# Adding x to the shared expert's output inside the expert stage of a four-layer kernel

## The diff under test

In attention 1, SP no longer loads the rows of the shared y and of x separately, and POOL's addition of the two is gone. SP loads one array of rows (from y) into `xall`, and DVE's first weighted addition takes it from there; the load of tile i is released by that addition for tile i-2 instead of by POOL's addition. In the expert stage, SP loads the 256 rows of x of each shared tile into `y_out` (`load_add`, three steps behind the load of the tile), DVE adds b2 to it (`bias_x`), and DVE's output adds the down product to that instead of to b2. Routed tiles are as before. Two more steps of the routed tiles are written out ahead of the loop on every engine that uses `expert_steps`.

```diff
@@ -1088,7 +1088,6 @@
         xall, xn4, mx, pos, wts, bo_row = (env[n] for n in ("xall", "xn4", "mx", "pos", "wts", "bo_row"))
         KD, VD, wq16, wo, sel, bq16 = (pr[n] for n in ("KD", "VD", "wq16", "wo", "sel", "bq16"))
 
-        y_sh = sb("y_sh", [P, 2, D])
         y_exp = sb("y_exp", [P, 2, 2, D])
         acc = sb("acc", [P, 2, D])
         stat, stat2 = sb("stat", [P, 2, 6]), sb("stat2", [P, 2, 6])
@@ -1114,12 +1113,11 @@
         psW = pb("psW", [P, 512])
 
         ld_x = [sem(f"ld_x{k}") for k in range(2)]
-        ld_y = [sem(f"ld_y{k}") for k in range(2)]
         ld_e = [sem(f"ld_e{k}") for k in range(2)]
-        names = ("shared_added weighed stats_in rstd_in shift_in xn_done xT_ready x_hi x_lo q_ready q_hi q_lo "
+        names = ("weighed stats_in rstd_in shift_in xn_done xT_ready x_hi x_lo q_ready q_hi q_lo "
                  "s_ready top_done m_ready m_copied e_ready exp_done pv_ready inverted o_normal oT_ready o_copied w_ready "
                  "bo_added x_out stats_out rstd_out shift_out xn4_done")
-        (shared_added, weighed, stats_in, rstd_in, shift_in, xn_done, xT_ready, x_hi, x_lo, q_ready, q_hi, q_lo,
+        (weighed, stats_in, rstd_in, shift_in, xn_done, xT_ready, x_hi, x_lo, q_ready, q_hi, q_lo,
          s_ready, top_done, m_ready, m_copied, e_ready, exp_done, pv_ready, inverted, o_normal, oT_ready, o_copied, w_ready,
          bo_added, x_out, stats_out, rstd_out, shift_out, xn4_done) = (sem(n) for n in names.split())
 
@@ -1144,9 +1142,8 @@
 
             def load(i, par):
                 if i >= 2:
-                    sp.wait_ge(shared_added, i - 1)
-                sp.dma_start(xall[:, i, :], d["x1"][i * P:(i + 1) * P, :]).then_inc(ld_x[par], 16)
-                sp.dma_start(y_sh[:, par, :], d["y"][i * P:(i + 1) * P, :]).then_inc(ld_y[par], 16)
+                    sp.wait_ge(weighed, 2 * (i - 2) + 1)
+                sp.dma_start(xall[:, i, :], d["y"][i * P:(i + 1) * P, :]).then_inc(ld_x[par], 16)
 
             def load_late():
                 sp.dma_start(sel[:, :], d["sel"]).then_inc(ps_["late_loaded"], 16)
@@ -1424,13 +1421,6 @@
                         out=y_exp[:, par, k, :], out_offset=None, in_=d["y"][:, :],
                         in_offset=bass.IndirectOffsetOnAxis(ap=pos[:, i, k:k + 1], axis=0)).then_inc(ld_e[par], 16)
 
-            def add_shared(i, par):
-                pool.wait_ge(ld_x[par], turns(i, par))
-                pool.wait_ge(ld_y[par], turns(i, par))
-                if i >= 2:
-                    pool.wait_ge(weighed, (i - 1) * 2)
-                nc.gpsimd.tensor_tensor(acc[:, par, :], xall[:, i, :], y_sh[:, par, :], ALU.add).then_inc(shared_added, 1)
-
             def add_bo(i, par):
                 if i == 0:
                     pool.wait_ge(ps_["late_loaded"], 48)
@@ -1445,7 +1435,7 @@
                     nc.gpsimd.tensor_tensor(dst[:, par, :], src[:, par, 1:2], consts[:, C_POW:C_POW + 1],
                                             ALU.pow).then_inc(done, 1)
                 return body
-            run([(0, gather), (1, add_shared), (4, add_bo), (9, power(mv2, rstd2, stats_out, rstd_out, xn4_done)),
+            run([(0, gather), (4, add_bo), (9, power(mv2, rstd2, stats_out, rstd_out, xn4_done)),
                  (2, power(mv, rstd, stats_in, rstd_in, xn_done))],
                 {4: [mask_low(0)], 11: [mask_low(1)], 19: [mask_low(2)], 27: [mask_low(3)],
                  22: [widen_weights(0)], 24: [widen_weights(1)], 26: [widen_weights(2)]})
@@ -1525,10 +1515,10 @@
                 nc.vector.reciprocal(cs[:, 6:8], cs[:, 4:6])
 
             def weigh_first(i, par):
-                dve.wait_ge(shared_added, i + 1)
+                dve.wait_ge(ld_x[par], turns(i, par))
                 dve.wait_ge(ld_e[par], 2 * turns(i, par))
                 nc.vector.scalar_tensor_tensor(out=acc[:, par, :], in0=y_exp[:, par, 0, :], scalar=wts[:, i, 0:1],
-                                               in1=acc[:, par, :], op0=ALU.mult, op1=ALU.add).then_inc(weighed, 1)
+                                               in1=xall[:, i, :], op0=ALU.mult, op1=ALU.add).then_inc(weighed, 1)
 
             def weigh_second(i, par):
                 dve.wait_ge(weighed, i * 2 + 1)
@@ -1665,6 +1655,7 @@
         ld_b, ld_row = sem("ld_b"), [sem(f"ld_row{k}") for k in range(2)]
         ld_w = [sem(f"ld_w{k}") for k in range(2)]
         st_y = [sem(f"st_y{k}") for k in range(2)]
+        ld_add, biased = [sem(f"ld_add{k}") for k in range(2)], sem("biased")
         scattered = [sem(f"scattered{k}") for k in range(2)]
         idx_done = sem("idx_done")
         route, picked_ready, counts_ready, exp_ready, table_ready = (sem(n) for n in (
@@ -1705,8 +1696,8 @@
             four_steps(eng, FIRST, SHARED, step)
             eng.wait_ge(table_ready, 1)
             routed[0] = True
-            peeled(SHARED, SHARED + 2)
-            four_steps(eng, SHARED + 2, NTILE, step)
+            peeled(SHARED, SHARED + 4)
+            four_steps(eng, SHARED + 4, NTILE, step)
             for t in range(NTILE, NTILE + max(lag for lag, _ in stages)):
                 step(t, t % 4)
         routed = [False]
@@ -1731,12 +1722,20 @@
                 sp.dma_start_transpose(xT[:, four, :].rearrange("p (c t) -> p c t", t=SLOT),
                                        d["xs"][bass.ds(i * SLOT, SLOT), :]).then_inc(ld_x[four], 16)
 
+            def load_add(i, four):
+
+                par = four % 2
+                if past(i, 2):
+                    sp.wait_ge(st_y[par], turns(i - 2, par))
+                sp.dma_start(y_out[:, par, :, :], d["x1"][bass.ds(i * SLOT, SLOT), :].rearrange("(k p) c -> p k c", p=P)
+                             ).then_inc(ld_add[par], 16)
+
             def store(i, four):
                 par = four % 2
                 sp.wait_ge(y_done, i + 1)
                 sp.dma_start(d["y"][bass.ds(i * SLOT, SLOT), :].rearrange("(k p) c -> p k c", p=P), y_out[:, par, :, :]
                              ).then_inc(st_y[par], 16)
-            LAG = 4
+            LAG, ADD = 4, 3
 
             def both(t, four):
                 if not isinstance(t, int) or t < NTILE:
@@ -1752,6 +1751,8 @@
 
             def with_pieces(t, four):
                 both(t, four)
+                if not isinstance(t, int) or t >= ADD:
+                    load_add(t - ADD, (four - ADD) % 4)
                 if past(t, 1):
                     load_pieces(t - 1)
             for t in range(FIRST):
@@ -1762,6 +1763,8 @@
                 sp.wait_ge(scattered[k], NT * 16)
             for t in range(SHARED, SHARED + 4):
                 both(t, t % 4)
+                if t < SHARED + ADD:
+                    load_add(t - ADD, (t - ADD) % 4)
             for k in range(2):
                 sp.wait_ge(w_lo[k], SHARED)
             load_second(sp, d, env)
@@ -1968,14 +1971,31 @@
                     nc.vector.tensor_tensor(h16[:, par, 1, sl], h32[:, u % 2, :], h16[:, par, 0, sl],
                                             ALU.subtract).then_inc(h_split, 1)
 
+            def shared_tile(i):
+
+                return i < SHARED if isinstance(i, int) else not routed[0]
+
+            def bias_x(i, four):
+
+                par = four % 2
+                if not shared_tile(i):
+                    return
+                dve.wait_ge(ld_add[par], turns(i, par))
+                nc.vector.tensor_tensor(y_out[:, par, :, :], y_out[:, par, :, :],
+                                        b2[:, 0:D].unsqueeze(1).to_broadcast([P, 2, D]), ALU.add).then_inc(biased, 1)
+
             def output(i, four):
-                e, par = expert(dve, i), four % 2
+                shared = shared_tile(i)
+                e, par = 0 if shared else expert(dve, i), four % 2
                 dve.wait_ge(y_ready, i + 1)
+                if shared:
+                    dve.wait_ge(biased, i + 1)
                 if past(i, 2):
                     dve.wait_ge(st_y[par], turns(i - 2, par))
                 for r in range(2):
                     last = nc.vector.scalar_tensor_tensor(out=y_out[:, par, r, :], in0=psY[par][:, r * D:(r + 1) * D],
-                                                          scalar=UNSCALE, in1=b2[:, bass.ds(e * D, D)],
+                                                          scalar=UNSCALE,
+                                                          in1=y_out[:, par, r, :] if shared else b2[:, bass.ds(e * D, D)],
                                                           op0=ALU.mult, op1=ALU.add)
                 last.then_inc(y_done, 1)
             def weights_low(t, par):
@@ -1985,7 +2005,7 @@
                     dve.wait_ge(w_hi[k], (t + 1) * 2)
                     nc.vector.tensor_tensor(flatW[:, bass.ds((REST[k] + t) * 2048 + 1024, 1024)], stage[:, k, :],
                                             flatW[:, bass.ds((REST[k] + t) * 2048, 1024)], ALU.subtract).then_inc(w_lo[k], 1)
```

(2 more changed lines are left out.)

## The program it belongs to

```python
x = x + attention_0(layernorm(x), ctx)
# mixture of experts on n = layernorm(x), 8 experts of width 1024, the best 2 of each row
h = relu(einsum('td,edf->tef', n, W1) + b1)
sparse = einsum('te,tef,efd->td', combine, h, W2) + combine @ b2
shared = relu(n @ Ws1 + bs1) @ Ws2 + bs2          # a ninth expert, for every row
x = x + sparse + shared
x = x + attention_1(layernorm(x), ctx)
x = x + quantised_ffn(layernorm(x))
```

## Baseline

| | before |
|---|---|
| time, median of 3 (lowest to highest) | 1204.68 us (1202.07 to 1206.01) |
| the profiled execution's own time | 1198.22 us |
| its span, first to last instruction | 1196.6 us |
| mean granted TensorE clock | 0.958 of full speed |
| PE busy | 1045.4 us (87%) |
| DVE busy | 801.0 us (67%) |
| ACT busy | 573.8 us (48%) |
| POOL busy | 447.1 us (37%) |
| HBM read, written | 56.90 MB, 46.73 MB |

### One profiled run, no edit

One profiled execution on the slowest core, in us unless ns is written; L12 is line 12 of the kernel. 1 busy time (PEld: TensorE's weight loads), 2 busy tenths in 40 slices (PEclk: granted clock), 3 DMA queues, 4 the chain that ended last, 5 costly groups with the idle time before them and its releaser, 6 DMA issues. The chain is left out here.

```text
span 1196.6 us, 30461 instructions
## 1 busy us (share of the span) xinstructions
PE 1045.4 (87%) x9431; PEld 876.7 (73%) x9437; DVE 801.0 (67%) x1923; ACT 573.8 (48%) x1328; POOL 447.1 (37%) x554
## 2 busy tenths in 40 slices
PE   5778888589999899999999999996498998995957
PEld 4556666478888788888888888885387888982324
DVE  3699999487676545544454554444689898855958
ACT  1756667257676433333333333331244654545974
POOL 1467777306656200000000000002865687613757
PEclk9899999799999999999999999999599999997979
DMA  4245554538888442222112222203442426100004
GB/s 159 81 143 170 170 169 130 160 104 254 237 250 242 140 90 53 53 53 52 41 46 53 53 53 53 53 26 108 118 132 69 79 81 145 56 1 1 1 1 141
DMA packets 141374, 120.21 MB, mean 100 GB/s; under 512 B 73184, under 2 KB 129760, under 8 KB 141168
## 3 DMA queue, kind: packets, MB, share of 16 engines
q1 hardware_dynamic: 133104, 95.53, 29.2%
q0 software_dynamic: 7472, 22.20, 5.9%
q10 hardware_dynamic: 720, 1.47, 0.3%
HBM read 56.90 MB, written 46.73 MB: 87 GB/s over the span
## 5 line engine op out<-in xcount | busy, mean ns | idle before, releaser
L1860 ACT ACTIVATE e_h<-e_psH,e_b 128x256 f32<-128x256 f32 x440 | 182.9, 471 | 322.8 <-PE e_psH L1817 225.6
L1817 PE MATMUL e_psH<-eT,W_all 128*128 128x256 f16 x2640 | 301.8, 275 | 15.1 <-PEq L527 6.1
L1833 PE MATMUL e_psY<-W_all,e_h 128*128 (+1 forms) x2640 | 297.0, 273 | 0.0
L1817 PEld LDWEIGHTS e_psH<-eT,W_all 128*128 (+1 forms) x2640 | 260.0, 99 | 48.2 <-issue 12.6
L1833 PEld LDWEIGHTS e_psY<-W_all,e_h 128*128 128x128 f16 x2640 | 258.3, 98 | 29.9
L1392 POOL MEMSET a_top<- 128x256 f32 x1 | 0.3, 312 | 425.6 <-POOLq L1617 425.6
L1968 DVE TENSOR_TENSOR e_h<-e_h 128x512 f16<-128x512 f32 x220 | 152.8, 694 | 7.6
L1966 DVE CAST e_h<-e_h 128x512 f16<-128x512 f32 x220 | 95.1, 432 | 75.7 <-ACT e_h L1860 72.6
L1977 DVE SCALAR_TENSOR_TENSOR e_y_out<-e_psY,e_b 128x256 f32<-128x256 f32 x110 | 41.5, 418 | 132.2 <-PE e_psY L1833 130.6
L1423 POOL DMA_INDIRECT a_y_exp<-y_dram,pos x64 | 62.7, 980 | 62.5 <-DVE xall L1535 52.2
L1794 POOL DMA_INDIRECT xs_dram<-e_rows,e_idx x64 | 74.1, 1157 | 26.4 <-issue 17.1
(11 more groups left out here) (225 smaller groups left out, 1786.5 us busy)
## 6 DMA issues: line engine op xcount, KB each, us to landing
stage<-in_w SPq DMA_DIRECT2D x36, 512.0 KB, 4.2
y_dram<-e_y_out SPq DMA_DIRECT2D x55, 256.0 KB, 2.2
xs_dram<-zero SPq DMA_DIRECT2D x32, 312.0 KB
a_x_in<-in_x SPq DMA_DIRECT2D x32, 128.0 KB, 2.0
a_x_res<-in_x SPq DMA_DIRECT2D x32, 128.0 KB, 2.2
x_dram<-a_x_out SPq DMA_DIRECT2D x32, 128.0 KB, 3.1
xs_dram<-a_xs SPq DMA_DIRECT2D x32, 128.0 KB, 1.7
e_rows<-xs_dram POOLq DMA_DIRECT2D x8, 512.0 KB, 5.2
```

The costliest lines, as they stand in the source:

```text
L1817: last = nc.tensor.matmul(psH[u][:, k * SLOT:(k + 1) * SLOT], flatW[:, bass.ds(e * 4096 + ((m * 2 + wh) * 1024 + f * P), P)], xT[:, four, ...
L1833: last = nc.tensor.matmul(psY[par][:, r * D:(r + 1) * D], h16[:, par, hh, f * SLOT + r * P:f * SLOT + (r + 1) * P], flatW[:, bass.ds(e * 4 ...
L1860: nc.scalar.activation(h32[:, u % 2, k * SLOT:(k + 1) * SLOT], psH[u][:, k * SLOT:(k + 1) * SLOT], ACT.Relu, bias=b1[:, bass.ds(e * FC + 2 ...
```

## Expected

The prediction took PE to bound the shared expert steps and DVE most of attention 1. Minus 7 us in attention and plus 4 us in the experts gave minus 3 us: 1201.7 us, range 1194 to 1209.

## Measured

The kernel needs nearly the same time, 0.46% more.

The changed kernel takes 1210.86 us (median of 20 runs, 1204.8 to 1217.86); the kernel before took 1202.93 us in the same comparison (median of 20, 1196.75 to 1211.79). The ratio is 1.0046, with a 95% interval from 1.0027 to 1.0064: slower by half a per cent, where 1201.7 us and a small gain had been forecast, and 1210.86 us lies above the range of the forecast.

What follows compares the result with a forecast made beforehand.

Steps and rivals of the forecast that it cites:

- an estimated 2 us: End of the shared tiles: tile 13's output slips to about 406 us, tile 15's split behind it; 2 us not hidden.
- DVE's additions fit under PE: Shared expert steps: DVE's 16 additions of about 0.7 us fit under PE, which is busy all of the time.
- The traffic: Expert stage: a quarter megabyte more per tile on busy DMA delays the end of the scatters by an estimated 1.5 us.
- 0.7 us for the addition ahead of the routing table: Expert stage: one of DVE's additions lies ahead of the routing table and so delays the scatters by 0.7 us.
- The gain in attention 1: Attention 1: four waits give back about 5 us, earlier POOL work 1.5 us, the missing load 0.5 us: minus 7 us.
- Minus 7 us in attention: Attention 1: the forecast's total gain from fewer waits, earlier POOL work and the missing load, minus 7 us.
- plus 4 us in the experts: Expert stage: the forecast's total losses from the delayed scatters and the late output of tile 13, plus 4 us.
- the way to slower: End of shared tiles: DVE stays behind, PE stalls two or three tiles, 10 us more, fill gives 4: 1211 us; slower 0.23.

## Review

### Why the prediction was wrong

**The main cause.** The changed kernel is slower by 0.46% (0.27% to 0.64%) because of the place of one transfer: SP issues the x rows of shared tile 13 behind its last weight loads, which wait (8.0 us) for the low halves of tile 14's weight blocks (what their 16-bit values leave over, made by DVE), and behind its wait for the scatters (1.4 us more). DVE, which works in program order, has made these low halves at 403.47 us and wants the rows next, but they are issued at 407.24 us. It waited 7.31 us for them, and the last low halves of the weight blocks stand behind that addition; PE needs them all before the first routed tile, and stood still for 16.12 us, where two traces of the old expert stage show 3.50 and 7.57 us. With the load ahead of the wait for the scatters only, DVE still waited 5.99 us and the ratio was 1.0031 (1.0003 to 1.0059). With that one load issued ahead of both waits of SP, and nothing else changed, the kernel took 1203.25 us, a ratio of 0.9989 (0.9969 to 1.001): the loss of 0.46% is gone. What is left of the change then breaks about even: the attention part alone gives 0.39% (0.10% to 0.68%), and the rest of the expert part takes 0.28% by the difference of the ratios, with an uncertainty of about 0.35% either way.

**The forecast saw this wait and mis-sized it.** It said that the load would stand behind the scatters, that DVE's output of tile 13 would slip to about 406 us, and that an estimated 2 us would not hide under PE's own wait. The output slipped to 411.56 us, and about 7 us did not hide: SP's wait for the low halves, which holds the load longer than the scatters do, was left out. The step that failed above all is what PE waits for at tile 16. The forecast followed only the split of tile 15, which PE needs later, and left out that PE's code waits ahead of tile 16 for all the low halves. Between the output of tile 13 and the last of them lie a split of 4.4 us, a wait of 1.7 us for ACT and 2.4 us of low halves, and none of it overlaps with DVE's wait. From that output to PE's resumption it took 10.15 us (421.71 - 411.56), so even an output at 406 us, as forecast, would have brought PE to about 416 us (an estimate), 11 us behind the 405.13 us of before and not 2. PE's waits ahead of tile 16 in three other kernels:

```profile
412.52 6.80 PE L1807 MATMUL e_psH<-eT,W_all 128*128 128x256 f16 x48 [7.57 <-issue]
...
416.31 3.90 PE L1817 MATMUL e_psH<-eT,W_all 128*128 128x256 f16 x21 [8.89 <-issue]
...
410.81 7.80 PE L1821 MATMUL e_psH<-eT,W_all 128*128 128x256 f16 x48 [9.44 <-issue]
```

These are the kernel with the attention part alone, whose expert stage is the old one, the kernel before with the additions alone, and the changed kernel with the load at its place and no additions. Without the misplaced load PE waited 3.5 to 9.5 us in five traces, with it 14.5 to 16.1 us in three.

**"DVE's additions fit under PE" failed.** The forecast took DVE's idle time of nearly 9 us in 30 as room for 16 additions of 0.7 us. But DVE and ACT hand the work to each other in a ring: output, split, relu, the scaled and high halves, the low halves. The low halves of the kernel before and then those of the changed one, in two steps where nothing waited for a transfer:

```profile
280.68 2.36 DVE L1986 TENSOR_TENSOR W_all<-stage,W_all 128x1024 f16<-128x1024 f32 x2 [1.63 <-ACT W_all L1873]
289.71 2.37 DVE L1986 TENSOR_TENSOR W_all<-stage,W_all 128x1024 f16<-128x1024 f32 x2 [1.48 <-ACT W_all L1873]
```

```profile
283.50 2.36 DVE L2006 TENSOR_TENSOR W_all<-stage,W_all 128x1024 f16<-128x1024 f32 x2 [1.58 <-ACT W_all L1876]
285.77 0.69 DVE L1984 TENSOR_TENSOR e_y_out<-e_y_out,e_b 128x512 f32<-128x512 f32 x1
293.23 2.39 DVE L2006 TENSOR_TENSOR W_all<-stage,W_all 128x1024 f16<-128x1024 f32 x2 [1.68 <-ACT W_all L1876]
```

A round took 9.03 us before and 9.73 us after: all of the 0.7 us shows, idle time or not. The shortest round from tile 2 on was 9.0 to 9.4 us in the four traces without the additions and 9.7 to 9.9 us in the four with them. Waits for weight loads make it 10.1 us on average before (tiles 3 to 14), still under PE's 10.48 us for a tile, and 10.7 to 11.3 us in the changed kernel and the two that differ from it only at tile 13. So the last low halves, which ended 2.2 and 5.9 us after PE had run out of work in two traces of the old expert stage, ended 7.8 us after it with the additions alone and 15.1 us after it in the changed kernel. With only these additions put into the kernel before, it took 1210.38 us, a ratio of 1.0052 (1.0026 to 1.0078). The cost does not add up with the others, though: with the x loads in and tile 13's at its place, leaving the additions out gave 1202.5 us against 1203.25 us, 0.07% with an uncertainty of about 0.3%. The loads may lengthen the rounds too (11.2 and 10.6 us on average in two kernels with the loads and without additions, 10.1 and 10.3 us in two with neither), so that either uses up the lead; that is read from single traces and is not shown.

The Trainium skill, on the page "Perfetto Trace Analysis", section "Optimization Strategy", says to find the gaps of the bounding engine and the semaphore that each of them waits on, and to make those dependencies start sooner. Here the gap of 16.12 us before tile 16 was such a place, and one load started sooner gave 0.57%.

**The traffic.** The forecast put it at 1.5 us on the end of the scatters, and 0.7 us for the addition ahead of the routing table. The table was ready 1.6 us later (267.38 us against 265.78 us), and SP's first load behind the scatters stood at 405.33 us instead of 401.07 us; but the kernel with the attention part alone, which loads no x in the expert stage, had it at 406.64 us. The DMA share from 340 to 380 us went from 0.85 to 0.94. In single executions such times differ by some microseconds without any change, so no run shows this term, and its size stays open; with the misplaced load the scatters were not what PE waited for last. The Trainium skill, on the page "DMA: Bandwidth & Descriptors", section "Issuing engines are not separate DMA queues", says that transfers issued by SP, ACT and GpSimd run on the same 16 DMA engines and interleave. Whether SP's x loads delayed POOL's transfers by this is not shown: the rows for the scatters, which POOL issues, landed 6.9 us after issue (median) in the changed kernel and 5.8 us in the kernel before, but over all eight traces 4.9 to 8.3 us with the x loads and 4.6 to 5.8 us without.

**The gain in attention 1 was about right.** The forecast was 7 us: four waits of DVE for POOL's addition, 6.5 us in all, of which 5 would come back, 1.5 us from POOL operations that start earlier, and 0.5 us ahead of the parameters. The attention part alone gave a ratio of 0.9961 (0.9932 to 0.999), 4.7 us, or 7.5 us by the medians. The stage itself gave somewhat more than the forecast: from its first load to DVE's last first weighted addition it took 218.0 and 217.4 us in two traces with POOL's addition and 207.0 to 209.4 us in six without. Most of it comes where the pipeline fills, as forecast: the fourth of these additions began 28.2 us after the first load before, and 20.1 us after it in the changed kernel. Why the timed gain is less than the 8 to 11 us of the stage stays open. Of the waits 1.6 us are left, now for the gathers. That DVE bounds the rest of that stage and gains little there held too: its 32 first weighted additions are 6.5 us shorter in the trace, most of it where they had run into a POOL operation on two arrays (2.98 us for one at 845.70 us; the longest is now 1.91 us).

**The sum.** Minus 7 us in attention was about right, and plus 4 us in the experts was 10 us by the ratios (14 us between the medians), about 7 of them from one transfer. The forecast named the way to slower itself, DVE held at the end of the shared tiles, and gave it too small a chance. That it put it at 1211 us, as measured, is in part luck: its sum comes to 1211 us only if the 10 us stand in place of the plus 4 us (1204.7 - 4 + 10), and to 1215 us if they come on top; and PE stood still once, for 16.12 us, not for two or three tiles.

### What to carry to other kernels

An in-order queue makes each new transfer wait for everything that stands before it: put a new load where its consumer needs it, and look at every wait in front of it, at the seams between stages above all (here two, and moving the load past one of them was not enough). An engine with idle time has no room if that time is its turn in a ring with another engine: measure one undisturbed round, add the new work to it, and compare it with the time of the bounding engine; what matters is the lead at the next place where somebody waits for all of it. Two causes that use up the same lead need not add: here one of them cost 0.52% alone and 0.07%, with an uncertainty of 0.3%, beside the other.

### What the runs showed of the hardware

- A load of 256 KB issued onto the busy DMA engines was used 3.5 us (issued 407.24 us, used 410.77 us) to 5.5 us (410.20 us, 415.65 us) later.
- The granted clock was 0.74 and 0.84 of full speed in the two windows of 20 us around the wait of 16 us, against 0.91 and 1.00 around the wait of 3.5 us: means of windows that hold stretches at both of its levels, 2.4 and 1.2 GHz, after PE had stood still. The first up product behind it took 7.74 us instead of 5.40 us, so this wait of PE cost 2.3 us more than it lasted. The kernel before pays 1.7 us of it too (7.08 us), and in all eight traces it was 1.4 to 2.7 us, behind waits of 3.5 to 16.1 us.
- Executions spread in more than one stage: with the same instructions in the expert stage, the last low halves began at 401.44 us and at 408.48 us, and behind attention 1 the same instructions took 152.9 to 159.0 us in eight traces.
